# Reciprocals of the second softmax by DMA and ScalarE instead of TensorE, in a two-layer attention tower on one core

## The chip, the core and the metric

One core of a Trainium2 chip. The metric is the device time of one execution in microseconds (us), here the median of three runs. All times below are us unless marked otherwise. TensorE (PE) multiplies matrices, VectorE (DVE), ScalarE (ACT) and GpSimd (POOL) work elementwise, and SyncE (SP) issues DMAs. PEld is TensorE's loading of weights.

## The reference

512 samples have 40 embedding rows each of 32 channels, gathered from 40 tables. Two layers of field attention follow, then a small dense net:

```python
for wq, wk, wv, cw in params:            # two layers
    x0_wk = inputs * wk                  # inputs: (512, 40, 32)
    x0_wv = inputs * wv
    xi_wq = res * wq                     # res: inputs, then the first layer's 200 outputs
    phi = einsum('bfk,bgk->bkfg', x0_wk, xi_wq)
    alpha = softmax(phi, axis=2)         # over the 40 fields f
    x = alpha * transpose(x0_wv, (0, 2, 1))[:, :, :, None]
    out = einsum('bkc,cj->bjk', x.reshape(Bb, Kk, -1), cw[0])
    outs.append(out); res = out
z = concatenate(outs, axis=1).sum(axis=-1)
# then: concat with 16 dense values, 512 relu, 256 relu, 1
```

## The kernel before, in words

Four samples (a quad) times 32 channels fill the 128 partitions, so there are 128 quads, and one turn of a loop per quad. Every engine runs its own list of turns, written out by hand in its `turn(t, ...)`; semaphores tie them together, and an engine does its list strictly in order. In turn t different stages work on different quads. The numbering below is that of the turn: "quad t+4" is done in turn t.

Layer 0 (40 x 40 scores a row): GpSimd makes the factors and the outer product (`make_abc`, `make_phi0`, line 410, quad t+4); VectorE subtracts a bound of the row (`shift0`, line 541, t+4); ScalarE takes the exponential a turn later (`exp_0`, line 644); VectorE sums it and takes the reciprocal (`sum_0`, `rec_0`, lines 477, 484, t+3); GpSimd multiplies twice (`scale_x0`, lines 400, 403, t+3). In the next turn TensorE transposes the result in 13 pieces (`turn_x0`, line 739, t+2), ScalarE copies them out of PSUM (`keep_x0T`, line 605), and TensorE multiplies them with the weights in two groups of 7 and 6 pieces (`out0_of`, line 812; each piece shows as two matmuls). VectorE turns the product into c (`make_c`, line 508), SyncE stores c twice to DRAM and loads it in another order as u (`double_c`, lines 253, 258), and ScalarE makes `xphi` of it (`split_c`, line 634).

Layer 1 (40 x 200 scores a row, five blocks r of eight fields): `phi_of` (line 787) makes the scores of one block in the PSUM tile `pF`, `exp_1` (line 622) takes the exponential into `ex`, and the next block may overwrite `pF` only after that. `sums_of` (line 768) adds up over fields in `pS`; GpSimd adds blocks 0 and 1 first (`add_pair`, line 395). One turn later VectorE takes the reciprocal of `pS` (`rec_1`, line 490, quad t-1), TensorE spreads it over the fields into the two halves of `pR` with matmuls against a 0/1 matrix, in two groups of two samples (`spread_rec`, line 823), and VectorE multiplies `ex` sample by sample (`norm`, line 500, b = 0 to 3). `xsum_of` (lines 835, 840) forms the weighted sum of a sample in `pX`, which shares the PSUM bank `pSX` with `pS`; ScalarE copies it out (`keep_xsum`, line 640), and SyncE writes it to DRAM (`spill`, line 263).

From turn 34 to 129 each turn also does one of 96 steps of the second layer's product for an earlier chunk of 128 samples: SyncE loads a block of x and of weights (`load_step`, lines 270, 274), TensorE transposes (line 752) and multiplies (`contract`, line 800), VectorE adds (`add_z1`). The last chunk's 32 steps and the dense net come after the loop.

The embeddings come in four chunks of 128 samples. The first is gathered ahead of the loop, the other three during the turns that `LOOPS` (line 52) names: GpSimd issues `FETCH` = 5 indirect DMAs (line 344) per two turns, three in the even turn and two in the odd one, over 16 turns a chunk. After each of these stretches TensorE and ScalarE rearrange the chunk (`prepare`), and SyncE writes it to DRAM (`store_rows`, whose wait for the landing shows at line 290, the head of the next loop). SyncE's turn is: `load_er(t+5)`, `load_ea(t+3)`, a step's loads, `double_c(t+2)`, `spill(t-1)`. In the set-up it also copies the weights of the second layer from DRAM to DRAM in 14 DMAs (`turn_cw1`, lines 223, 228).

Of the kernel before, what the change touches and what calls it, by code (L numbers as in the profile page):

```python
# [21 lines left out]
GROUPS = [range(0, 7), range(7, NCH)]  # L22
# [8 lines left out]
FETCH = 5  # L31
LAG = 34
RING = 12

# [10 lines left out]
def step_of(t):  # L45
# [5 lines left out]
LOOPS = [(2, 18, 1, None), (18, 34, 2, None), (34, 50, 3, 0), (50, 66, None, 0), (66, 98, None, 1),  # L51
         (98, 124, None, 2)]
# [21 lines left out]
def cin_tower(nc, ids, tables, dense, wa, wq1, wd, cw0, cw1, w1, b1, w2, b2, w3, consts, x_scratch, out):  # L74
    with ExitStack() as ctx:
# [9 lines left out]
        def dram(name, shape):  # L85
# [3 lines left out]
        c_rows = dram("c_rows", (B, 2, K * G))  # L89
        cw0_gf = dram("cw0_gf", (F, F, G))  # L90
# [11 lines left out]
        spread = sb("spread", [P, KH, P])  # L102
# [31 lines left out]
        rec1 = sb("rec1", [P, G])  # L134
        xsum = sb("xsum", [P, XW])
# [36 lines left out]
            phi_made exp_made pair_made sums_made rec_made rec_spread mult_made x_summed xsum_kept spilled  # L172
# [4 lines left out]
        gathered = [sem(f"gathered_{i}") for i in range(4)]  # L177
        ring_loaded = [sem(f"ring_loaded_{r}") for r in range(RING)]
        N_LOADS, N_TOP = 14, 7
        N_CONST = 12  # L180
# [10 lines left out]
        def _(sp):  # L191
# [58 lines left out]
            def double_c(t):  # L250
                sp.wait_ge(s["c_made"], t + 1)
                for r in range(2):
                    sp.dma_start(c_rows[bass.ds(t * NB, NB), r, :].rearrange("b (k g) -> b k g", k=K), c1[:]
                                 ).then_inc(s["c_stored"], 16)
                if counts(t):
                    sp.wait_ge(s["xphi_made"], t)
# [8 lines left out]
            def load_step(t, chunk):  # L265

                q = t - LAG
                if counts(q):
                    sp.wait_ge(s["step_turned"], q)
                sp.dma_start(xq[:], x_out[bass.ds(q - XB * chunk, 1), chunk * P:(chunk + 1) * P, :].rearrange(  # L270
                    "o b x -> (o b) x")).then_inc(s["step_loaded"], 16)
                if counts(q):
# [27 lines left out]
            loop(19, 32, None)  # L300
            sp.wait_ge(s["spilled"], 16 * 32)
            sp.wait_ge(s["cw1_turned"], 16 * 14)
            loop(33, 34, 0)
            store_rows(2)
            loop(35, 50, 0)
            store_rows(3)
            loop(51, 64, 0)
            sp.wait_ge(s["spilled"], 16 * 64)
# [723 lines left out]
```

## Time and profile before

| | |
|---|---|
| median of three runs | 2956.62 (2954.44 to 2968.44) |
| the profiled execution's own time | 2966.72 |
| its span | 2964.9 |
| granted clock of TensorE, mean of the span | 0.974 |
| busy: PE, PEld, DVE, ACT, POOL | 92%, 73%, 67%, 54%, 79% |
| DMA: bytes, mean rate | 138.37 MB, 47 GB/s |

The profile is of one execution; its span leaves out what lies before the first and after the last instruction, 1.8 us here. Busy shares are means over set-up, three kinds of turn and the end, so they don't tell what a turn waits for. That is read from single turns: an instruction's row has its start, its duration, engine, line and tiles, and in brackets the idle time of its engine ahead of it with the one that ended it.

### The profile page before, as it was taken

What the parts mean: (1) busy time and instruction counts of PE and PEld (TensorE: products, weight loads), DVE (VectorE), ACT (ScalarE), POOL (GpSimd) and SP (SyncE); (2) the same over time, 40 slices, a digit from 0 to 9 for tenths busy, and PEclk for the clock granted to TensorE, in tenths of its full rate; (3) what the DMA queues carried; (4) which work ended last, traced back from release to release, by engine and by line L of the source; (5) the groups of instructions that cost most, each with busy time, mean ns of one, the idle gap of its engine ahead of it and who ended that gap; (6) DMA issues with size and microseconds to landing.
All of it is one profiled execution on the core that took longest, in us unless ns stands there. A gap on an engine that the chain in (4) does not pass through costs nothing.

```text
span 2964.9 us, 104003 instructions
## 1 busy us (share of the span) xinstructions
PE 2726.2 (92%) x43272; PEld 2169.7 (73%) x43272; DVE 1984.3 (67%) x1919; ACT 1593.7 (54%) x1977; POOL 2354.0 (79%) x1444
## 2 busy tenths in 40 slices
PE   0779898899899999999999999999999999999977
PEld 0667777777777777777777777777777877777745
DVE  1356676676667676677777777777777777777630
ACT  1445555555555555565555555555555565655511
POOL 6869888888889888888888888888888888888600
PEclk9899999999999999999999999999999999999979
DMA  3311111111112111121111111111111111111122
GB/s 87 90 44 29 31 27 29 50 26 27 33 31 63 47 44 40 41 67 43 44 45 44 48 42 47 45 43 46 45 47 46 43 45 44 48 43 46 49 69 89
DMA packets 162308, 138.37 MB, mean 47 GB/s; under 512 B 48218, under 2 KB 160794, under 8 KB 162235
## 3 DMA queue, kind: packets, MB, share of 16 engines
q1 hardware_dynamic: 157114, 134.72, 16.2%
q0 software_dynamic: 5120, 2.63, 0.6%
q8 instruction: 51, 0.84, 0.1%
q14 instruction: 23, 0.18, 0.0%
HBM read 89.46 MB, written 55.52 MB: 49 GB/s over the span
## 4 chain that ended last, share of the span: by engine, by line
PE 54%; POOL 27%; issue 8%; ACT 6%; SPq 2%; DMA 1%; DVE 1%; ACTq 0%; POOLq 0%; DVEq 0%
PE pO L812 13%; PE pF L787 12%; PE pSX L835 7%; PE pSX L768 7%; POOL x L403 6%; POOL pair L395 5%; PE pF L739 5%; POOL x L400 5%; POOL x L410 4%; POOL stage L344 4%; PE pR L823 3%; ACT ex L622 2%; PE pSX L840 2%; ACT x L644 1%; PE pO L800 1%
## 5 line engine op out<-in xcount | busy, mean ns | idle before, releaser
L622 ACT ACTIVATE ex<-pF 128x1600 f32<-128x1600 f32 x640 | 967.5, 1512 | 871.3 <-PE pF L787 871.1
L500 DVE TENSOR_TENSOR ex<-ex,pR 128x2000 f32<-128x2000 f32 x512 | 1122.4, 2234 | 188.4 <-PE pR L823 188.4
L787 PE MATMUL pF<-xphi,wphi 32*128 32x200 f32 x10240 | 702.3, 357 | 38.8 <-ACT ex L622 18.4
L812 PE MATMUL pO<-cw_sb,x0T 124*128 124x200 f32 (+1 forms) x3328 | 634.6, 342 | 1.3 <-ACT x0T L609 1.3
L787 PEld LDWEIGHTS pF<-xphi,wphi 32*128 32x128 f32 x10240 | 489.2, 186 | 166.7 <-issue 74.4
L410 POOL TENSOR_TENSOR x<-abc 128x1600 f32<-128x1600 f32 x128 | 368.6, 2880 | 301.8 <-PE pF L739 301.5
L812 PEld LDWEIGHTS pO<-cw_sb,x0T 124*128 124x128 f32 (+1 forms) x3328 | 556.2, 191 | 62.4 <-issue 60.3
L490 DVE RECIPROCAL rec<-pSX 128x200 f32<-128x200 f32 x128 | 180.2, 1408 | 536.4 <-PE pSX L768 536.4
L395 POOL TENSOR_TENSOR pair<-ex 128x1600 f32<-128x1600 f32 x128 | 460.5, 3597 | 29.0 <-ACT ex L622 29.0
L403 POOL TENSOR_TENSOR x<-x,abc 128x1600 f32<-128x1600 f32 x128 | 463.0, 3617 | 10.0
L835 PE MATMUL pSX<-ex,vsel 128*32 128x200 f32 x8192 | 442.2, 335 | 0.0
L400 POOL TENSOR_TENSOR x<-x,rec 128x1600 f32<-128x1600 f32 x128 | 369.4, 2886 | 15.7 <-DVE rec L484 11.2
L768 PE MATMUL pSX<-ex,sel 128*32 128x200 f32 x6144 | 351.8, 348 | 0.3 <-ACT xsum L640 0.3
L372 POOL TENSOR_TENSOR wphi<-a_m,mask 128x1280 f32<-128x1280 f32 x128 | 302.8, 2366 | 23.3 <-PE pF L787 5.2
L739 PE MATMUL pF<-cst,x 128*124 128x128 f32 (+1 forms) x1664 | 228.9, 293 | 78.3 <-POOL x L403 77.8
L835 PEld LDWEIGHTS pSX<-ex,vsel 128*32 128x32 f32 x8192 | 245.5, 111 | 62.3 <-issue 0.5
L823 PE MATMUL pR<-rec,spread 32*128 32x200 f32 x2048 | 244.4, 356 | 26.0 <-DVE rec L490 20.3
L605 ACT COPY x0T<-pF 124x512 f32<-124x512 f32 x384 | 203.5, 593 | 117.9 <-PE pF L739 115.0
L739 PEld LDWEIGHTS pF<-cst,x 128*124 128x124 f32 (+1 forms) x1664 | 201.2, 151 | 82.6 <-issue 74.8
L477 DVE TENSOR_REDUCE sum<-x 128x40 f32<-128x1600 f32 x128 | 232.0, 1812 | 25.6 <-ACT x L644 25.6
L768 PEld LDWEIGHTS pSX<-ex,sel 128*32 128x32 f32 x6144 | 163.9, 111 | 115.9 <-issue 71.5
L541 DVE TENSOR_TENSOR x<-x,pR 128x1600 f32<-128x1600 f32 x128 | 233.1, 1821 | 6.7 <-POOL x L410 2.1
(86 smaller groups left out, 2408.8 us busy)
## 6 DMA issues: line engine op xcount, KB each, us to landing
c_rows<-c SPq DMA_DIRECT2D x256, 100.0 KB
u<-c_rows SPq DMA_DIRECT2D x128, 200.0 KB, 2.4
cwq<-cw_b SPq DMA_DIRECT2D x96, 195.3 KB
x_scratch<-xsum SPq DMA_DIRECT2D x128, 125.0 KB, 2.5
xq<-x_scratch SPq DMA_DIRECT2D x96, 125.0 KB
ex<-cw_b SPq DMA_DIRECT2D x32, 195.3 KB
e_rows<-ekf SPq DMA_DIRECT2D x8, 640.0 KB, 4.0
ea<-e_rows SPq DMA_DIRECT2D x128, 40.0 KB, 1.8
```

What stands on the lines that cost most here:

```text
L395: pool.tensor_tensor(pair[:], ex[:, u, :, 0, :], ex[:, u, :, 1, :], ALU.add).then_inc(s["pair_made"], 1)
L400: pool.tensor_tensor(v, v, rec0[:].unsqueeze(2).to_broadcast([P, F, F]), ALU.mult).then_inc(s["x0_scaled"], 1)
L403: pool.tensor_tensor(v, v, abc[:, u, 2, :].unsqueeze(1).to_broadcast([P, F, F]), ALU.mult).then_inc(s["x0_made"], 1)
L410: pool.tensor_tensor(x0[:, u, :].rearrange("p (g f) -> p g f", f=F), abc[:, u, 1, :].unsqueeze(2).to_broadcast([P, F, F]), abc[:, u, 0, :] ...
L500: dve.tensor_tensor(ex[:, u, b, :, :], ex[:, u, b, :, :], pR[:, b % 2, 0:KH * G].unsqueeze(1).to_broadcast([P, Q, KH * G]), ALU.mult).then ...
L622: nc.scalar.activation(ex[:, u, :, r, :], pF[:, :, 0:KH * G], ACT.Exp).then_inc(s["exp_made"], 1)
L739: ins = pe.transpose(pF[0:n, ch // 4, (ch % 4) * P:(ch % 4 + 1) * P], x0[:, u, ch * ROWS0:ch * ROWS0 + n], ident)
L768: ins = pe.matmul(pS[K * b:K * b + K, :], sel[:, h, :], src, start=(r == 2 and h == 0), stop=(r == Q - 1 and h == KH - 1), skip_group_chec ...
L787: ins = pe.matmul(pF[:, b, h * G:(h + 1) * G], wphi[K * b:K * b + K, u, n:n + P], xphi[K * b:K * b + K, u, h * G:(h + 1) * G], start=True, ...
L812: ins = pe.matmul(pO[:, 0:G], x0T[0:n, ch, :], cw0_sb[0:n, ch, :], start=(ch == 0), stop=(ch == NCH - 1))
L823: ins = pe.matmul(pR[:, b % 2, h * G:(h + 1) * G], spread[K * b:K * b + K, h, :], rec1[K * b:K * b + K, :], start=True, stop=True, skip_gr ...
L835: pe.matmul(pX[K * c:K * c + K, 0:G], w[:, h * Q + c, :], ex[:, u, b, c, h * G:(h + 1) * G], start=False, stop=False, skip_group_check=True)
```

## The change

The reciprocal isn't spread by matmuls any more. SyncE stores it to a DRAM tensor `r_rows`, loads it back four times, once for each sample, each time repeated over the eight groups of 16 partitions, and ScalarE copies each sample's into a half of `pR`. The sums of the last block open TensorE's turn, the fourth weighted sum of a quad moves to the next turn and waits for the next reciprocal, the three other ones are set between other work, layer 0's product comes in three groups of 3, 5 and 5 pieces, VectorE's first sum and reciprocal of layer 0 come right behind `rec_1`, and SyncE's order is new. Gathers are four per two turns over 20 turns a chunk. The diff, cut to its core:

```diff
-GROUPS = [range(0, 7), range(7, NCH)]
+GROUPS = [range(0, 3), range(3, 8), range(8, NCH)]
-FETCH = 5
+FETCH = 4
+COPIES = [(), (0, 1), (2,), (3,), ()]
-LOOPS = [(2, 18, 1, None), (18, 34, 2, None), (34, 50, 3, 0), (50, 66, None, 0), (66, 98, None, 1),
-         (98, 124, None, 2)]
+LOOPS = [(2, 22, 1, None), (22, 34, None, None), (34, 54, 2, 0), (54, 66, None, 0), (66, 86, 3, 1),
+         (86, 98, None, 1), (98, 124, None, 2)]
...
+        r_rows = dram("r_rows", (NB, K * G))
+        rec_bc = sb("rec_bc", [P, NB, KH * G])
...
+            def store_rec(t):
+                sp.wait_ge(s["rec_made"], t + 1)
+                sp.dma_start(r_rows.rearrange("b (k g) -> (b k) g", g=G), rec1[:]
+                             ).then_inc(s["rec_stored"], 16)
+            def load_rec(t):
+                sp.wait_ge(s["rec_stored"], t * 16 + 16)
+                for j in range(NB):
+                    src = r_rows[j].rearrange("(k x) -> k x", k=KL)
+                    sp.dma_start(rec_bc[:, j, :], src.unsqueeze(0).to_broadcast([F8, KL, KH * G])
+                                 ).then_inc(rec_loaded[j], 16)
...
             def turn(t, u, chunk=None):
+                step = chunk is not None and step_of(t + 1)
+                if live(t - 1):
+                    store_rec(t - 1)
+                    load_rec(t - 1)
+                if live(t - 2):
+                    spill(t - 2)
+                if step:
+                    sp.wait_ge(s["spilled"], t * 16 - 16)
+                    load_block(t + 1, chunk)
+                    load_cw(t + 1, chunk)
+                if live(t + 3):
+                    load_ea(t + 3)
+                if live(t + 2):
+                    store_c(t + 2)
                 if live(t + 5):
                     load_er(t + 5)
-                if live(t + 3):
-                    load_ea(t + 3)
-                if chunk is not None and step_of(t + 1):
-                    load_step(t + 1, chunk)
                 if live(t + 2):
-                    double_c(t + 2)
-                if live(t - 1):
-                    spill(t - 1)
+                    load_u(t + 2)
...
-            for t in range(-5, 1):
+            for t in range(-5, 3):
                 turn(t, t % 2)
             turn_cw1()
-            loop(1, 18, None)
+            loop(3, 22, None)
             store_rows(1)
...
             def norm(t, u, b):
-                dve.wait_ge(s["rec_spread"], t * 2 + b // 2 + 1)
+                dve.wait_ge(s["rec_copied"], t * 4 + b + 1)
...
                 if live(t - 1):
                     rec_1(t - 1)
+                if live(t + 3):
+                    sum_0(t + 3, 1 - u)
+                    rec_0(t + 3)
                 if step:
                     add_z1(t, chunk)
                 if live(t - 1):
                     norm(t - 1, 1 - u, 0)
                     norm(t - 1, 1 - u, 1)
-                if live(t + 3):
-                    sum_0(t + 3, 1 - u)
-                    rec_0(t + 3)
...
+            def copy_rec(t, j):
+                if counts(t * 4 + j - 1):
+                    act.wait_ge(s["mult_made"], t * 4 + j - 1)
+                if j == 0:
+                    act.wait_ge(s["phi0_shifted"], min(t + 5, QUADS) if isinstance(t, int) else t + 5)
+                act.wait_ge(rec_loaded[j], t * 16 + 16)
+                nc.scalar.copy(pR[:, j % 2, 0:KH * G], rec_bc[:, j, :]).then_inc(s["rec_copied"], 1)
...
                 for r in range(Q):
                     if live(t):
                         exp_1(t, u, r)
+                    if r == 0 and live(t - 2):
+                        keep_xsum(t - 2)
+                    if live(t - 1):
+                        for j in COPIES[r]:
+                            copy_rec(t - 1, j)
                     if r == 2 and live(t + 1):
                         split_c(t + 1, 1 - u)
...
             def xsum_of(t, u, b):
...
+                if b == NB - 1 and live(t + 1):
+                    pe.wait_ge(s["rec_made"], t + 2)
...
             def turn(t, u, fetched, chunk):
                 step = chunk is not None and step_of(t)
+                if live(t - 1):
+                    sums_of(t - 1, 1 - u, Q - 1)
...
                 if step:
                     turn_step(t)
-                if live(t - 1):
-                    sums_of(t - 1, 1 - u, Q - 1)
+                if live(t - 2):
+                    xsum_of(t - 2, u, 3)
                 if live(t):
                     phi_of(t, u, 0, step)
                 if step:
                     contract(t)
-                if live(t - 1):
-                    spread_rec(t - 1, 0)
+                if live(t + 2):
+                    out0_of(t + 2, 0, step)
                 if live(t):
                     phi_of(t, u, 1)
                 if live(t + 2):
-                    out0_of(t + 2, 0, step)
+                    out0_of(t + 2, 1, step)
                 if live(t):
                     phi_of(t, u, 2)
...
                 if live(t + 2):
-                    out0_of(t + 2, 1, step)
-                if live(t - 1):
-                    spread_rec(t - 1, 1)
+                    out0_of(t + 2, 2, step)
                 if live(t):
                     phi_of(t, u, 3)
                     sums_of(t, u, 2)
...
                     xsum_of(t - 1, 1 - u, 0)
-                    xsum_of(t - 1, 1 - u, 1)
                 if live(t):
                     phi_of(t, u, 4)
                     sums_of(t, u, 3)
+                if live(t - 1):
+                    xsum_of(t - 1, 1 - u, 1)
+                if live(t):
                     sums_of(t, u, 1)
                 if live(t - 1):
                     xsum_of(t - 1, 1 - u, 2)
-                    xsum_of(t - 1, 1 - u, 3)
```

## Rows read from the trace of the kernel before

**Rows 1.** Timeline of VectorE, the reciprocal: start us, us; in brackets idle time before

```profile
152.73 1.41 DVE L490 RECIPROCAL rec<-pSX 128x200 f32<-128x200 f32 x1 [3.41 <-PE pSX L768]
190.38 1.41 DVE L490 RECIPROCAL rec<-pSX 128x200 f32<-128x200 f32 x1 [11.97 <-PE pSX L768]
...
1510.73 1.41 DVE L490 RECIPROCAL rec<-pSX 128x200 f32<-128x200 f32 x1 [3.36 <-PE pSX L768]
1531.40 1.41 DVE L490 RECIPROCAL rec<-pSX 128x200 f32<-128x200 f32 x1 [3.37 <-PE pSX L768]
...
2850.00 1.41 DVE L490 RECIPROCAL rec<-pSX 128x200 f32<-128x200 f32 x1 [6.53 <-PE pSX L768]
```

**Rows 2.** Chain that ended last, a turn without gathers: start us, us, engine, tile

```profile
1502.68 0.68 PE pSX L835 x16
...
1510.74 0.96 PE pF L787 x16
1511.70 0.88 PE pO L800 x4
1512.57 0.88 PE pR L823 x8
...
1514.44 2.57 PE pO L812 x14
```

**Rows 3.** Timeline of GpSimd, the outer product, in turns with gathers

```profile
767.85 2.88 POOL L410 TENSOR_TENSOR x<-abc 128x1600 f32<-128x1600 f32 x1 [2.52 <-PE pF L739]
...
788.91 2.88 POOL L410 TENSOR_TENSOR x<-abc 128x1600 f32<-128x1600 f32 x1 [1.12 <-PE pF L739]
...
811.20 2.88 POOL L410 TENSOR_TENSOR x<-abc 128x1600 f32<-128x1600 f32 x1 [1.12 <-PE pF L739]
```

**Rows 4.** Timeline of VectorE in the turn of rows 2

```profile
1513.50 4.38 DVE L500 TENSOR_TENSOR ex<-ex,pR 128x2000 f32<-128x2000 f32 x2 [0.53 <-PE pR L823]
...
1519.96 0.14 DVE L522 TENSOR_REDUCE ends<-abc 128x1 f32<-128x40 f32 x1
...
1521.05 4.38 DVE L500 TENSOR_TENSOR ex<-ex,pR 128x2000 f32<-128x2000 f32 x2 [0.71 <-PE pR L823]
1525.35 0.36 DVE L508 TENSOR_TENSOR c<-pO,wq_row 128x200 f32<-128x200 f32 x1
...
1526.21 1.82 DVE L541 TENSOR_TENSOR x<-x,pR 128x1600 f32<-128x1600 f32 x1
```

**Rows 5.** Timeline of SyncE, DMA issues of the same turn

```profile
1525.90 1.36 SPq L253 DMA_DIRECT2D c_rows<-c  x2
1530.29 0.36 SPq L258 DMA_DIRECT2D u<-c_rows  x1
1530.90 0.59 SPq L263 DMA_DIRECT2D x_scratch<-xsum  x1
```

**Rows 6.** Page, part 6: DMA issues, KB each, median us to landing

```profile
u<-c_rows SPq DMA_DIRECT2D x128, 200.0 KB, 2.4
...
x_scratch<-xsum SPq DMA_DIRECT2D x128, 125.0 KB, 2.5
```

**Rows 7.** Stretch while cwq lands: us, busy, granted clock, DMA share, GB/s

```profile
1519.40:1519.60 0.20, 0.20 (x3) 0.20 (x2) 0.20 (x1) 0.20 (x2) 0.20 (x1) 1.00 0.31 120
```

**Rows 8.** Page, part 5, and groups by line: busy us, mean ns

```profile
L622 ACT ACTIVATE ex<-pF 128x1600 f32<-128x1600 f32 x640 | 967.5, 1512 | 871.3 <-PE pF L787 871.1
...
L634 ACT ACTIVATE xphi<-u,sgn 128x400 f32<-128x400 f32 x128 | 79.3, 619 | 8.1 <-DMA u<-c_rows 8.1
```

**Rows 9.** SyncE: issues of the weights' DMAs, and a row of its waits

```profile
128.93 13.89 SPq L223 DMA_DIRECT2D cw_b<-cw_dram  x6
142.87 14.23 SPq L228 DMA_DIRECT2D cw_b<-cw_dram  x8
...
SPq L290 <- DMA e_rows<-ekf: 12.9, 3, 4.7
```

**Rows 10.** One microsecond in the gather stretch: TensorE busy, granted clock, DMA

```profile
1079.00:1080.00 1.00, 1.00 (x6) 0.50 0.73 201
```

More of the change, by code:

```diff
@@ L177, in cin_tower @@
         gathered = [sem(f"gathered_{i}") for i in range(4)]
+        rec_loaded = [sem(f"rec_loaded_{j}") for j in range(NB)]
         ring_loaded = [sem(f"ring_loaded_{r}") for r in range(RING)]
         N_LOADS, N_TOP = 14, 7
-        N_CONST = 12
+        N_CONST = 10
         EKF0 = 4
@@ L254, in double_c, with load_u @@
                                  ).then_inc(s["c_stored"], 16)
+            def load_u(t):
                 if counts(t):
@@ L294, in _ @@
             store_rows(0)
-            for t in range(-5, 1):
+            for t in range(-5, 3):
                 turn(t, t % 2)
             turn_cw1()
-            loop(1, 18, None)
+            loop(3, 22, None)
             store_rows(1)
-            loop(19, 32, None)
-            sp.wait_ge(s["spilled"], 16 * 32)
+            loop(23, 32, None)
             sp.wait_ge(s["cw1_turned"], 16 * 14)
-            loop(33, 34, 0)
+            loop(33, 54, 0)
             store_rows(2)
-            loop(35, 50, 0)
+            loop(55, 64, 0)
+            loop(65, 86, 1)
             store_rows(3)
-            loop(51, 64, 0)
-            sp.wait_ge(s["spilled"], 16 * 64)
-            loop(65, 96, 1)
-            sp.wait_ge(s["spilled"], 16 * 96)
+            loop(87, 96, 1)
             loop(97, 122, 2)
-            for t in range(123, QUADS):
+            for t in range(123, QUADS + 1):
                 turn(t, t % 2, 2)
@@ L328, in _ @@
                 load_ring(i, "cw")
-            turn(QUADS, 0, 2)
+            turn(QUADS + 1, 1, 2)
             sp.wait_ge(s["spilled"], 16 * QUADS)
@@ L420, in fetch_some @@
                     pool.wait_ge(s["e2_kept"], EKF0 + done)
-                for f in range(3) if u == 0 else range(3, FETCH):
+                for f in range(u * FETCH // 2, (u + 1) * FETCH // 2):
                     fetch(chunk, i * FETCH + f, stage[:, f, :], s["fetched"])
@@ L456, in _ @@
             dve.tensor_reduce(sgn[:], delta[:, 0:KL], AX_X, ALU.add).then_inc(k, 1)
-            for h in range(KH):
-                dve.tensor_copy(spread[:, h, :].rearrange("p (f k) -> p f k", k=KL),
-                                delta[:, h:K:KH].unsqueeze(1).to_broadcast([P, F8, KL])).then_inc(k, 1)
             dve.wait_ge(k, 4)
@@ L671, in turn @@
                     major_some(u, *fetched)
-                if live(t - 1):
-                    keep_xsum(t - 1)
             def prepare(c):
@@ L813, in out0_of @@
                                     start=(ch == 0), stop=(ch == NCH - 1))
-                if g == 1:
+                if g == 2:
                     ins.then_inc(s["out0_made"], 1)
-            def spread_rec(t, pair):
-                pe.wait_ge(s["rec_made"], t + 1)
-                if pair:
-                    pe.wait_ge(s["mult_made"], t * 4 + 2)
-                for h in range(KH):
-                    for b in range(2 * pair, 2 * pair + 2):
-                        ins = pe.matmul(pR[:, b % 2, h * G:(h + 1) * G], spread[K * b:K * b + K, h, :],
-                                        rec1[K * b:K * b + K, :], start=True, stop=True, skip_group_check=True)
-                ins.then_inc(s["rec_spread"], 1)
             def xsum_of(t, u, b):
```

29 lines of the change are left out of this document (14 added, 15 removed).

## The prediction

> **What bounds the kernel now.** I read the shares of the engines first (the table above): TensorE is the busiest engine. Then I read when VectorE starts the reciprocal of the second softmax, once a turn [rows 1]. From the second to the last it takes 2850.00 - 152.73 = 2697.3 us for 126 turns. Turns without gathers take 20.66 (1510.73 to 1531.40). One turn in the set-up takes 37.65, so 17.0 are lost there. With 78 x 20.66 = 1611.5 for the turns without gathers, 2697.3 - 17.0 - 1611.5 = 1068.8 are left for the 48 turns with gathers: 22.27 each, the three changes of loop among them.
>
> The chain of waits in a turn without gathers is TensorE's own work, one product after the other [rows 2]; what the other engines do lies beside it. In the turns with gathers GpSimd sets the pace. Its lap, from one outer product of layer 0 to the next, is 21.06 with two gathers and 22.29 with three [rows 3]; the mean is 21.68, and the turns take 0.59 more than that, for the changes of loop and for moments like that of [rows 10], where TensorE had 0.50 of its clock, the 1.2 GHz level.
>
> **What the change takes from TensorE.** The two groups of eight matmuls that spread the reciprocal (line 823) go. The first took 0.88 [rows 2]. The second does the same work but runs between the matmuls of the scores, so it gives back between nothing and 0.88. TensorE's turn falls from 20.66 to between 18.9 and 19.8. The fourth weighted sum, the last sums and the groups of layer 0's product only change place: TensorE's work is the same. The `spread` constant and its copies in the set-up are gone, which is worth nothing that shows.
>
> **What takes its place: a loop through the DMA queue.** The first multiplication (`norm`, b = 0) of a turn now waits for: reciprocal, store, load, ScalarE copy. SyncE's queue is in order, and the store stands behind `load_u` of the turn before, which waits for the landing of two stores of c. c is made late in VectorE's turn. So I count a lap from the start of one first multiplication to the next:
> - to the end of `make_c` [rows 4]: first pair 4.38, the three small reductions 0.38 (1519.96 to 1521.05 less the wait of 0.71), 4.30 to the start of c, 0.36; less 0.1 by which neighbours overlap: 9.3. The first sum and reciprocal of layer 0 no longer lie between the pairs; they move into the wait ahead.
> - c's stores are issued 0.19 after that (1525.71 to 1525.90), the load of u 4.39 later, and the next DMA behind u 0.61 later [rows 5]. That is 5.2, and the place where the store of the reciprocal now stands. The reciprocal itself has been ready for over a microsecond by then, since c is made 2.3 ahead of the end of VectorE's turn (1525.71 to 1528.03 [rows 4]) and the reciprocal takes 1.41 [rows 1]: 5.2 - 2.3 - 1.41 = 1.5 lost in the queue.
> - the store to its landing: 2.5, that of the spill, which also follows u by 0.61 and moves 125 KB against 100 [rows 6].
> - the load to its landing: u's 2.4 for the same 128 rows of 1,600 bytes [rows 6], if it is spread over the same engines. If it runs on half of them, add half a microsecond: `cwq` moves 120 GB/s on 0.31 of the 16 engines [rows 7], 24 GB/s each; 205 KB take 0.53 on sixteen and 1.07 on eight. I take 2.9, as the load's source has eight repeats as its outer dimension where u has 128 rows.
> - the copy on ScalarE of 400 columns: between a quarter of an exponential of 1,600, 0.38, and the 0.62 of `split_c`, which has the same shape and a scale operand [rows 8]. I take 0.5, and 0.1 for the two hand-overs.
>
> 9.3 + 5.2 + 2.5 + 2.9 + 0.6 = 20.5. The bounds: 19.9 if both transfers land in 2.4 (below that the next loop holds, so nothing more is gained); 21.6 if the multiplication has in effect to wait until the second load has left the same eight engines, 1.07 later.
>
> The Trainium skill ("DMA: Bandwidth & Descriptors", on how many engines a DMA uses) says that a transfer is spread over the largest number up to 16 that divides the outermost sizes of both sides; that would be eight here. The 0.31 of `cwq`, whose outer size is 125, is five sixteenths and agrees. By that rule the lap is 20.5, without it 20.0.
>
> **The loop through the engines.** The fourth weighted sum waits until VectorE has read the sums, and what follows it on TensorE leads to the slot of the copies on ScalarE: reciprocal 1.41 [rows 1]; weighted sum 0.68 and a quarter of that for its narrow matmuls, 0.85; scores 0.96, contraction 0.88, six of fourteen matmuls of layer 0's product 1.10, scores 0.96 [rows 2]; exponential 1.51, copy 0.5 [rows 8]: 8.2, with hand-overs 8.3. Then VectorE to the end of its turn: 4.38 + 0.38 + 6.98 (1521.05 to 1528.03), less overlap, 11.6 [rows 4]. Together 19.9. So all loops lie between 18.9 and 20.5, and the saved matmuls are mostly given back: 20.5 against 20.66.
>
> **Gathers.** Four in two turns instead of five, over 60 turns instead of 48. Every turn now has the lap with two, 21.06 [rows 3], which is longer than 20.5; with the same 0.59 on top 21.65.
>
> **Moved at no cost,** and what hides it: the store of u's source, `er`, `ea`, the spill and the two loads of a step go past one another in SyncE's queue. SyncE issues 13 DMAs a turn where it had 8; 5 x 0.6 [rows 5] is 3 us of a queue that is mostly waiting. The spill now also has to land before the next step's loads; these have until the next turn. The four loads have left eight engines 2.9 + 3 x 1.07 = 6.1 after their issue, and the spill and a step's load after it take 2.5 each [rows 6]: 11 of a lap of 20. Were that cover gone, the transposes of the step would be late next. The copy of the sums (`keep_xsum`) after the first exponential lies in ScalarE's wait for scores.
>
> **Set-up, changes of loop, end.** SyncE issues fourteen DMAs of cw1 in one go, 128.93 to 157.10 = 28.2 [rows 9]. Before, what stood behind them was for turns ahead, and 17.0 of it showed. Now the store of a reciprocal that is wanted at once stands behind: 28 to 33, I take 30, +13. The three `store_rows` wait 12.9 / 3 = 4.3 each [rows 9] with the store of a reciprocal behind: with their issue 5 each, +15. After the last quad's reciprocal the way to the first multiplication was 1.4 (1512.14 to 1513.50) and is 6: +5.
>
> **Sum.** 66 x 20.5 + 60 x 21.65 = 1353 + 1299 = 2652; with 30, 15 and 5 it is 2702 against 2697: +5 on the profiled execution's 2966.7. That execution stands 10.1 above the median of the runs, 2956.6; on the median's scale the forecast is 2962, +0.2%. About 0.5% is what a measurement of this kernel can tell from no change.
>
> **Rivals.**
> (1) Faster: both transfers land in 2.4 and the loads use all engines, so the loop through the engines holds, 19.9, and TensorE keeps its full clock in the gather turns (half of the 0.59 goes): 66 x 19.9 + 60 x 21.3 + 50 = 2641, -56: 2900. For it: the laps are counted with waits that may overlap. Against: the queue order is fixed by the code.
> (2) Slower, one place: ScalarE's wait for the loaded reciprocal ahead of its third exponential. The four loads share eight engines, and if the second lands late the exponential behind it, the scores and all of VectorE's turn move with it. Price: 21.6 in turns without gathers and, since both loops then meet, 21.9 with them: 66 x 21.6 + 60 x 21.9 + 50 = 2790, +93: 3049. It decides from the point where store and load together take over 5.6 (then the lap passes 20.7).
> (3) Slower through TensorE's clock: in the 60 gather turns TensorE, with less work, waits longer for GpSimd, and comes to 1.2 GHz as in [rows 10]. If it does so in each, scores of 0.96 [rows 2] on the way to the pair sums double: 60 x 0.96 = +58: 3020. The Trainium skill ("TensorE: Matmul & The Clock Gate", Part 1) has the clock fall after idling; the trace has both levels, 0.50 [rows 10] and 1.00 [rows 7].
>
> **How the numbers follow.** Forecast 0.38, (1) 0.32, (2) 0.18, (3) 0.12. The forecast's own case, 2935 to 2990, lies 0.22 within half a per cent, 0.06 below, 0.10 above. So faster 0.06 + 0.32 = 0.38, same 0.22, slower 0.10 + 0.30 = 0.40. The range takes in (1) and, with its price, (2): 2890 to 3050.
>
> **What would show it.** Right: reciprocals 20.5 apart without gathers and near 21.6 with them; SyncE's store of the reciprocal over a microsecond behind the reciprocal's end, at once after u; ScalarE's copies or VectorE's multiplications waiting for a DMA; TensorE with idle time each turn that it hadn't. Wrong: reciprocals about 19.9 apart and copies that never wait for a load (1); waits for the second load of over a microsecond (2); a granted clock near 0.9 in the gather stretches (3); or a store of the reciprocal that doesn't stand behind u.

## The result and the profile after

The changed kernel takes 3140.49 us (median of four runs, 3138.08 to 3145.5) against 2961.35 for the kernel before on the same chip: a ratio of 1.0607, with an interval of 1.0573 to 1.0641. It is 6.1% slower, and outside the range of the prediction. The profiled execution took 3145.5, its span is 3143.7, and TensorE's mean granted clock is 0.96 where it was 0.974.

The reciprocals of [rows 1] are now these (timeline of VectorE, kernel after): three of the set-up, two of a turn with a step alone.

```profile
148.53 1.40 DVE L512 RECIPROCAL rec<-pSX 128x200 f32<-128x200 f32 x1
170.28 1.40 DVE L512 RECIPROCAL rec<-pSX 128x200 f32<-128x200 f32 x1
224.77 1.41 DVE L512 RECIPROCAL rec<-pSX 128x200 f32<-128x200 f32 x1 [0.47 <-PE pSX L802]
...
1507.07 1.40 DVE L512 RECIPROCAL rec<-pSX 128x200 f32<-128x200 f32 x1
1528.63 1.40 DVE L512 RECIPROCAL rec<-pSX 128x200 f32<-128x200 f32 x1
```

The distances between all 128 of them, averaged over the quads of one kind of turn (a kind as the changed kernel has it), give the table that the rest is read by. The last column is (after - before) times the number of turns.

| turns (quads) | before | after | sum of the difference, us |
|---|---|---|---|
| set-up (1 to 3) | 29.2 | 38.1 | +17.8 |
| gathers, no step (3 to 20) | 22.32 | 21.90 | -7.0 |
| neither (23 to 33; gathers before) | 22.79 | 21.25 | -15.4 |
| gathers and a step (35 to 52) | 22.18 | 23.84 | +28.3 |
| gathers and a step (67 to 84; no gathers before) | 20.66 | 24.10 | +58.4 |
| a step alone (55 to 65, 87 to 127) | 20.6 | 21.6 | +51.4 |
| three turns at each change of loop (20, 52, 84) | 21.0 | 26.6 | +49.7 |
| between (33 to 35, 65 to 67) | 21.1 | 22.9 | +7.2 |

Together they are +190 (2697.3 became 2887.5). The time after the last reciprocal fell from 114.9 to 107.7. So all kinds but two lost, the turns with gathers and a step most of all, where the forecast had 21.65.

The page of the kernel after shows a new kind of bound: in the chain's shares by engine (part 4) DMA now leads, and part 5 shows ScalarE's new copies and their wait.

```profile
DMA 23%; PE 17%; issue 17%; DVE 16%; POOL 13%; ACT 6%; SPq 5%; DVEq 1%; ACTq 0%; POOLq 0%
...
L659 ACT COPY pR<-rec_bc 128x400 f32<-128x400 f32 x512 | 250.8, 498 | 146.2 <-DMA rec_bc<-r_rows 144.6
```

Among the largest waits of the kernel after are three that the forecast did not price (us in total, times, longest):

```profile
POOL abc L383 <- DMA er<-e_rows: 426.5, 123, 34.2
DVE sum L499 <- ACT x L675: 397.1, 128, 9.1
...
PEld pO L846 <- DVE z L518: 176.9, 90, 2.5
```

A total of this kind is no cost yet: GpSimd's 426.5 for `er` turned out to be worth 23 us (below). What a wait is worth is read from a lap. First a turn with a step alone, by the chain that ended last (start us, us, what; its pieces under 0.1 and those called issue are left out):

```profile
1504.55 0.29 DVE c L530
...
1505.86 3.72 DMA c_rows<-c
1509.60 0.35 SPq L277
1510.06 2.47 DMA r_rows<-rec
1512.55 3.99 DMA rec_bc<-r_rows
1516.56 0.51 ACT pR L659
...
1527.42 3.68 DMA c_rows<-c
```

This is the loop through the DMA queue as forecast: c, its stores, u, only then the store of the reciprocal, the load, the copy. The store's issue at 1510.06 comes 1.59 after the reciprocal ended (1507.07 + 1.40), where 1.5 was forecast. The lap is 1527.42 - 1505.86 = 21.56, and one term is off: the load landed after 3.99, not 2.9. ScalarE's timeline shows that a second loop meets it there: the exponential of block 1, which has waited 2.66 for TensorE, ends at 1516.63, just as the load lands.

```profile
1515.13 1.50 ACT L644 ACTIVATE ex<-pF 128x1600 f32<-128x1600 f32 x1 [2.66 <-PE pF L821]
```

VectorE's timeline of the same turn shows what TensorE was late for:

```profile
1510.36 1.82 DVE L499 TENSOR_REDUCE sum<-x 128x40 f32<-128x1600 f32 x1 [1.89 <-ACT x L675]
...
1512.54 0.30 DVE L518 TENSOR_TENSOR z<-z,pO 128x200 f32<-128x200 f32 x1
1517.09 2.24 DVE L522 TENSOR_TENSOR ex<-ex,pR 128x2000 f32<-128x2000 f32 x1 [4.25 <-ACT pR L659]
```

The first sum waits 1.89 for ScalarE's exponential of layer 0, and `add_z1` (L518) stands behind the sum. The first group of layer 0's product waits for `add_z1`, and block 1 of the scores stands behind this group. From the reciprocal to the multiplication it is 1517.09 - 1507.07 = 10.02.

Then the turn with gathers and a step, by the same chain:

```profile
1851.29 1.65 PE pF L773 x13
...
1853.98 1.45 ACT x L675
1855.45 1.83 DVE sum L499
...
1857.62 0.31 DVE z L518
1857.98 1.28 PE pO L846 x6
1859.27 0.93 PE pF L821 x16
1860.22 1.52 ACT ex L644
1861.81 3.62 POOL pair L420
...
1867.81 2.90 POOL x L425
1870.78 3.61 POOL x L428
...
1874.51 3.03 PE pF L773 x13
...
1878.36 1.56 ACT x L675
```

No DMA is in it. The exponential of layer 0 (L675) releases VectorE's first sum; `add_z1` (L518) stands behind that sum; the first group of layer 0's product (L846) waits for `add_z1`, since both use the bank `pO`; block 1 of the scores (L821) stands behind this group; its exponential releases GpSimd's pair sum, behind which stand the two gathers (L369) and the scalings; the transposes, ScalarE's copies and the next exponential of layer 0 follow: 1853.98 to 1878.36, 24.38. Two of the moves make this loop together: `add_z1` behind the first sum, and the first group ahead of block 1. GpSimd's own lap with two gathers, 21.06 [rows 3], is shorter.

This lap holds a fall of TensorE's clock as well: behind 1.82 of idle time the transposes (L773) at 1874.51 took 3.03, and those a turn before, at full clock, 1.65. Two turns from reciprocal to reciprocal, the second with the fall (us, then busy us of PE, PEld, DVE, ACT and POOL with their instructions, granted clock, DMA share, GB/s):

```profile
1850.50:1873.70 23.20, 19.37 (x321) 15.26 (x321) 15.32 (x16) 14.35 (x21) 19.18 (x13) 1.00 0.30 81
1873.70:1898.28 24.58, 20.77 (x321) 16.65 (x321) 15.33 (x17) 14.19 (x19) 19.18 (x13) 0.93 0.28 77
```

Of the 34 turns of quads 35 to 52 and 67 to 84, the 17 at full clock take 23.18 to 23.30, and 16 with a stretch at 0.50 (1.2 GHz) take 24.43 to 24.72; quad 82 takes 27.38 and is left out of such counts here and below. So the loop itself is 23.2, and the clock adds 1.3 in about every other turn, some 21 us in all.

### The profile page after: what moved, and what is told of

Same layout as the page of the kernel before. It is cut to its first block, busy times and chain, and to the rows that moved or that the text cites. A ratio compares the mean times of both kernels' runs of the same rounds, so it can differ in the third digit from the quotient of the medians.

```text
span 3143.7 us, 102425 instructions
## 1 busy us (share of the span) xinstructions
PE 2595.7 (83%) x41224; PEld 2038.4 (65%) x41224; DVE 1967.8 (63%) x1917; ACT 1820.1 (58%) x2501; POOL 2353.3 (75%) x1444
## 4 chain that ended last, share of the span: by engine, by line
DMA 23%; PE 17%; issue 17%; DVE 16%; POOL 13%; ACT 6%; SPq 5%; DVEq 1%; ACTq 0%; POOLq 0%
DVE ex L522 11%; DMA rec_bc<-r_rows 8%; DMA c_rows<-c 7%; DMA r_rows<-rec 5%; PE pF L821 4%; PE pF L773 3%; PE pO L846 3%; POOL x L428 3%; DVE sum L499 3%; PE pSX L802 3%; POOL pair L420 3%; POOL x L425 2%; ACT x L675 2%; SPq L270 2%; PE pSX L861 2%
## 5 line engine op out<-in xcount | busy, mean ns | idle before, releaser
L846 PE MATMUL pO<-cw_sb,x0T 124*128 124x200 f32 (+1 forms) x3328 | 675.9, 348 | 152.5 <-DVE z L518 151.2
L821 PE MATMUL pF<-xphi,wphi 32*128 32x200 f32 x10240 | 625.4, 359 | 118.5 <-ACT ex L644 115.9
L846 PEld LDWEIGHTS pO<-cw_sb,x0T 124*128 124x128 f32 (+1 forms) x3328 | 558.0, 192 | 251.0 <-DVE z L518 176.9
L821 PEld LDWEIGHTS pF<-xphi,wphi 32*128 32x128 f32 x10240 | 426.1, 187 | 241.0 <-ACT ex L644 193.1
L861 PE MATMUL pSX<-ex,vsel 128*32 128x200 f32 x8192 | 457.1, 342 | 50.1 <-DVE rec L512 43.7
L499 DVE TENSOR_REDUCE sum<-x 128x40 f32<-128x1600 f32 x128 | 233.0, 1820 | 397.1 <-ACT x L675 397.1
L773 PE MATMUL pF<-cst,x 128*124 128x128 f32 (+1 forms) x1664 | 245.5, 307 | 140.2 <-POOL x L428 140.0
L861 PEld LDWEIGHTS pSX<-ex,vsel 128*32 128x32 f32 x8192 | 262.0, 112 | 145.8 <-issue 62.0
L383 POOL TENSOR_TENSOR abc<-er,w_row 128x40 f32<-128x40 f32 x128 | 34.4, 269 | 427.1 <-DMA er<-e_rows 426.5
L802 PE MATMUL pSX<-ex,sel 128*32 128x200 f32 x6144 | 343.9, 342 | 8.2 <-ACT e_f L613 8.1
L659 ACT COPY pR<-rec_bc 128x400 f32<-128x400 f32 x512 | 250.8, 498 | 146.2 <-DMA rec_bc<-r_rows 144.6
L773 PEld LDWEIGHTS pF<-cst,x 128*124 128x124 f32 (+1 forms) x1664 | 213.6, 158 | 145.9 <-issue 137.9
```

The source lines that it names most:

```text
L499: dve.tensor_reduce(sum0[:], x0[:, u, :].rearrange("p (g f) -> p g f", f=F), AX_X, ALU.add).then_inc(s["sum0_made"], 1)
L773: ins = pe.transpose(pF[0:n, ch // 4, (ch % 4) * P:(ch % 4 + 1) * P], x0[:, u, ch * ROWS0:ch * ROWS0 + n], ident)
L802: ins = pe.matmul(pS[K * b:K * b + K, :], sel[:, h, :], src, start=(r == 2 and h == 0), stop=(r == Q - 1 and h == KH - 1), skip_group_chec ...
L821: ins = pe.matmul(pF[:, b, h * G:(h + 1) * G], wphi[K * b:K * b + K, u, n:n + P], xphi[K * b:K * b + K, u, h * G:(h + 1) * G], start=True, ...
L846: ins = pe.matmul(pO[:, 0:G], x0T[0:n, ch, :], cw0_sb[0:n, ch, :], start=(ch == 0), stop=(ch == NCH - 1))
L861: pe.matmul(pX[K * c:K * c + K, 0:G], w[:, h * Q + c, :], ex[:, u, b, c, h * G:(h + 1) * G], start=False, stop=False, skip_group_check=True)
```

## The experiments

Lengths of turns below are means over the quads of the table: *gathers* (no step), *neither*, *both* (35 to 52; 67 to 84 where named) and *step alone* (87 to 126). Experiments 1 to 9 are one execution each, 10 to 12 medians of four. The kernel before that ran beside them took 2954.6 to 2960.8 in the median.

**1. `add_z1` first.** The kernel after, with one order of VectorE undone:

```diff
+                if step:
+                    add_z1(t, chunk)
                 if live(t + 3):
                     sum_0(t + 3, 1 - u)
                     rec_0(t + 3)
-                if step:
-                    add_z1(t, chunk)
```

> Of the changed kernel, only VectorE's add_z1 goes back ahead of layer 0's sum and reciprocal. Theory (order on VectorE: the product of layer 0 waits for add_z1, which now waits behind a sum that waits for ScalarE's exponential): turns with gathers and steps fall from 23.9 (mean of 23.2 and 24.6) to 22.0-22.4, as those without steps; turns without gathers stay at 21.4-21.5, held by the DMA loop; in all 3140 to about 3070. Rival (the 0.9 MB of DMA a turn slows everything): within 15 us of 3140. Rival (TensorE's clock makes the gather turns long): within 15 us, every other gather turn still 24.6.

Measured: 3072.65, 68 less. *Both* fell from 23.84 to 22.85 and *step alone* from 21.6 to 21.25. The sum is as expected, but not its parts, so that it came out is in part luck: *both* fell by less, and *step alone* moved too. At full clock *both* takes 21.6 (10 turns, 21.58 to 21.63) where it took 23.2; but 23 turns now hold a stretch at 0.50 and take 23.1 to 23.8, where 16 did before, and that keeps the mean up. So the wait of `add_z1` is real, and behind it lie the clock and, with a step alone, a second loop of nearly that length.

**2. The store of the reciprocal ahead of the load of u.** The kernel after; the load of u moves to the next turn, between the store and the loads of the reciprocal:

```diff
                     store_rec(t - 1)
+                if live(t + 1):
+                    load_u(t + 1)
+                if live(t - 1):
                     load_rec(t - 1)
...
-                if live(t + 2):
-                    load_u(t + 2)
```

> Only the load of u moves: from the end of SyncE's turn to between the store and the loads of the reciprocal in the next turn, so that the store no longer stands behind the landing of c. Theory (loop through the queue holds the turns that have neither gathers nor steps): these 12 turns fall from 21.4 to 20.0-20.6; the turns with steps stay near 21.3-21.5, as the loop through add_z1 is as long; in all 3110 to 3130. Rival (DMA traffic is the cost, not the order): no turn changes by over 0.2. If the store in the queue were the whole cost, 60 us and more would go.

Measured: 3106.21. *Neither* fell from 21.25 to 20.31; *step alone* only from 21.6 to 21.44, *both* not at all (23.89). The queue's loop holds the turns with neither; where a step is there, another loop of nearly the same length stands beside it, as at ScalarE's copy above.

**3. `er` ahead of the stores of c.** The kernel after; GpSimd's 426.5 us of waiting have the load of `er` as releaser, which stands behind c's stores in SyncE's new order:

```diff
+                if live(t + 5):
+                    load_er(t + 5)
                 if live(t + 2):
                     store_c(t + 2)
-                if live(t + 5):
-                    load_er(t + 5)
```

> Only the load of er moves back ahead of the stores of c. Theory (GpSimd's lap in gather turns is longer because er lands late): GpSimd's wait for er, 426 us in all, goes; the 20 gather turns without steps fall from 22.0 to 21.1-21.4; gather turns with steps change little, because GpSimd then waits for the exponential of block 1; in all -15 to -25, 3115 to 3125. If er alone made the gather turns long, -100 and more.

Measured: 3117.66, 23 less. GpSimd's wait in the list of waits of this kernel:

```profile
POOL abc L383 <- DMA er<-e_rows: 47.4, 7, 26.5
```

379 us of waiting gone are worth 23 us of time. *Gathers* falls from 21.90 to 21.16, which is 13 us over its 17 turns; *both* doesn't fall (23.92), GpSimd only waits elsewhere there. At full clock *gathers* takes 21.1 in either kernel: what differs is that 7 of the 17 turns hold a stretch at 0.50 in the kernel after (23.0 each) and one here. So most of what the late `er` costs there comes through TensorE's clock, and experiment 9 bears that out: there `er` is late as before and the clock full, and *gathers* takes 21.38.

**4. The gathers alone.** The kernel before, with nothing but the new pace of gathers:

```diff
-FETCH = 5
+FETCH = 4
-LOOPS = [(2, 18, 1, None), (18, 34, 2, None), ...
+LOOPS = [(2, 22, 1, None), (22, 34, None, None), (34, 54, 2, 0), ...
```

> The kernel before with nothing but the gathers changed: four per two turns over 20 turns a chunk, rec spread by TensorE as before. Theory: GpSimd's lap with two gathers, 21.06 to 21.4, in 60 turns and 20.66 in the others; 48 x 22.27 + 18 x 20.66 ... in the prediction's terms 60 x 21.3 + 66 x 20.66 = 2642 against 2680: 2910 to 2930, faster by 1 to 1.7%. Rival (gathers spread over more turns cost as much as they save): 2950 to 2970.

Measured: 2926.14. By the kinds of the table, turns with gathers take 21.06 to 21.24 and those without 20.4 to 20.7; the three at each change of loop take 22.5. This part of the change is a gain of 1.1% (experiment 11).

**5. The same loads on more engines.** The kernel after, with loads of the same size that have 128 rows as outer dimension:

```diff
-                    src = r_rows[j].rearrange("(k x) -> k x", k=KL)
-                    sp.dma_start(rec_bc[:, j, :], src.unsqueeze(0).to_broadcast([F8, KL, KH * G])
+                    src = c_rows[0:NB, :, :].rearrange("b s (k x) -> (b s k) x", k=KL)
+                    sp.dma_start(rec_bc[:, j, :], src
                                  ).then_inc(rec_loaded[j], 16)
```

> Of the changed kernel, the four loads of the reciprocal read 128 different rows of c_rows (the first quad's) in place of 16 rows repeated eight times: the same 205 KB each into the same place, but with 128 as the outer size on both sides. So it leaves out the right reciprocals; the waits are the same. Theory (the load landed later than I took because it runs on half of the engines): the first load lands in 2.4-3.0 instead of 3.7-4.0, turns with neither gathers nor steps fall from 21.25 to 20.2-20.7, those with steps little (21.6 to 21.3-21.5, the loop through add_z1), in all 3095 to 3130. Rival (the landing is late because of the amount of data or of the DRAM write just ahead): no turn changes by over 0.2.

Measured: 3105.67, *neither* 20.05, *step alone* 21.35, *both* 23.88. In its chain the first load lands after 2.35 to 2.97, mostly 2.5 to 2.6:

```profile
1493.99 2.54 DMA rec_bc<-c_rows
```

With the form of the change it was 3.36 to 4.19, and 3.72 to 4.02 in most turns. The stretches of half a microsecond while the loads run (columns as above) show why; first the kernel after, then this one:

```profile
1518.00:1518.50 0.50, 0.50 (x4) 0.50 (x4) 0.50 (x1) 0.50 (x2) 0.50 (x1) 1.00 0.51 144
```

```profile
1495.50:1496.00 0.50, 0.50 (x16) 0.26 (x8) 0.00 (x0) 0.00 (x0) 0.50 (x1) 1.00 0.98 330
```

The load with eight repeats outermost keeps 0.51 of the 16 DMA engines busy, the one with 128 rows 0.98. By the rule of the Trainium skill ("DMA: Bandwidth & Descriptors", "Why a DMA increments its semaphore by 16 and not by 1", on how many engines a DMA uses) the former runs on eight engines, and the trace agrees. So the form of the load costs what the forecast lacked, over a microsecond; the forecast had given it half a microsecond. The two loads also differ in that one reads rows just written and repeats them; what of the price that makes was not measured apart.

**6. The three orders undone together** (edits 1, 2 and 3 on the kernel after).

> All three orders undone at once: add_z1 ahead of layer 0's sum, the store of the reciprocal ahead of the load of u, er ahead of c. The reciprocals still go by DMA and ScalarE, with the same traffic. Theory (three orders, each on another loop): turns without gathers 20.2-20.6, with gathers 21.1-21.6, set-up and changes of loop as in the changed kernel but for the queue: 2915 to 2955. Rival (traffic or TensorE's clock): what one order gave is taken back elsewhere, over 3000.

Measured: 2991.70, a miss by 37. *Step alone* is 20.51 and *neither* 19.69, as expected; neither edit 1, 2 nor 5 alone had brought the former below 21.25, so two loops of some 21.4 did stand beside each other there. But *both* stays at 22.53 (22.82 in quads 67 to 84). TensorE's timeline in two of these turns, the transposes:

```profile
1694.89 1.63 PE L774 MATMUL pF<-cst,x 128*124 128x128 f32 x13 [1.85 <-POOL x L429]
1716.47 2.38 PE L774 MATMUL pF<-cst,x 128*124 128x128 f32 x13 [1.88 <-POOL x L429]
```

After the second wait they take 2.38, and a stretch of two microseconds (us, TensorE's busy time and matmuls, clock, DMA share, GB/s) shows half the clock just then:

```profile
1718.00:1720.00 2.00, 2.00 (x18) 0.50 0.47 126
```

**7. TensorE's spread in the new order.** The kernel after without store, loads and copies; the matmuls of before spread the reciprocal:

```diff
-                    store_rec(t - 1)
-                    load_rec(t - 1)
...
-                        for j in COPIES[r]:
-                            copy_rec(t - 1, j)
...
                     contract(t)
+                if live(t - 1):
+                    spread_rec(t - 1, 0)
...
                     out0_of(t + 2, 2, step)
+                if live(t - 1):
+                    spread_rec(t - 1, 1)
```

> The changed kernel with its new orders and gathers, but the reciprocal spread by TensorE as before: no store, no loads, no copies. Theory (the DMA way costs its loop in turns without gathers, the set-up's stall and part of the changes of loop; the order of add_z1 costs the gather turns with steps whichever way the reciprocal goes): turns without gathers 20.7-21.3, gather turns with steps still 23.0-23.9, set-up 16 less, in all 3040 to 3090. Rival (all of the loss is in the DMA way): 2930 to 2960.

Measured: 3081.65. *Both* is 23.82, the same as with the DMAs (23.84): there the orders hold, not the transfers. The way through DRAM thus costs 59 us as the kernel stands; by stretches 32 in the set-up, 27 at the changes of loop and 17 in the turns with neither, while *step alone* is 0.4 longer without it. That last is a miss: 22.0 where 20.7 to 21.3 was expected, so the orders alone hold those turns as well. Two more numbers miss: the set-up gives back twice the 16 that was expected, and *neither* falls to 19.57, below that range.

**8. and 9. TensorE kept busy.** In turns with gathers, seven products of 128x128 that nobody reads, ahead of the transposes: once on kernel 6, once on the kernel after.

```diff
+                if fetched is not None:
+                    for i in range(7):
+                        pe.matmul(pF[:, i % NB, 0:P], ident, ident, start=True, stop=True)
```

> The kernel with the three orders undone, and in its 60 gather turns TensorE does seven products nobody reads (128 x 128, into the free score tile, about 1.6 us) in the time in which it waits for GpSimd ahead of the transposes. Theory (what keeps its gather turns with steps at 22.5-22.8 is TensorE's clock: every other turn it idles 1.9 us and then runs at 0.50): granted clock of the gather stretch 1.00 in place of 0.95, these turns 21.2-21.6, in all 2935 to 2960. Rival (the DMA way or ScalarE's copies hold these turns): no faster, or slower by the added work, 2990 to 3040.

> The changed kernel itself with the same seven products in its gather turns. Theory (there the order of add_z1 sets the lap, and the clock only adds to every other turn): gather turns with steps 23.9 to 23.2-23.4, all alike, in all -20 to -40: 3100 to 3120. Rival (the clock is most of the loss): 21.5 and 3040. Rival (no part of it): 3140 or over.

Measured: 2949.44 on kernel 6, 42 less *with more work*, and 3130.6 on the kernel after, 10 less than a median whose four executions lie 7 apart, and a miss. The stretch of 1700 to 1980 (busy us of PE, PEld, DVE, ACT and POOL with their instructions, granted clock, DMA share, GB/s), kernel 6 first, then with the products:

```profile
1700.00:1980.00 280.00, 249.20 (x3901) 195.51 (x3901) 187.21 (x183) 174.45 (x245) 234.44 (x148) 0.95 0.29 84
```

```profile
1700.00:1980.00 280.00, 265.42 (x4249) 212.05 (x4245) 194.06 (x191) 178.14 (x254) 240.10 (x151) 0.99 0.29 84
```

On kernel 6 the clock goes from 0.95 to 0.99 in this stretch, and *both* falls from 22.53 to 21.61, which is what its turns at full clock took without the products (21.57 to 21.67). On the kernel after the clock stays at 0.96 and *both* at 23.83: 13 turns still hold a stretch at 0.50, elsewhere in the turn. Only *gathers*, where no such stretch is left, falls from 21.90 to 21.38. So this run doesn't take the clock's price out of the changed kernel; it is read from its own turns above, 1.3 in about every other one.

**10. Two orders undone with TensorE's spread** (edits 1 and 3 on kernel 7).

> The reciprocal spread by TensorE, with the change's new place of the last sums and the fourth weighted sum, its three groups and its gathers, but add_z1 ahead of layer 0's sum and er ahead of c as before. Theory (the orders on VectorE and SyncE were the loss, the new order on TensorE is not): turns without gathers and steps 19.6, with steps 20.3-20.7, gather turns 21.1-21.4, set-up 65 to the fourth reciprocal: 2895 to 2925, as fast as the gathers alone or faster by up to 1%. Rival (the new order on TensorE needs the DMA way to pay): 2930 to 2980.

Measured: 2929.84, ratio 0.9906 (0.989 to 0.9923). *Step alone* is 20.57: the two orders explain what was missed in 7. *Both* is 21.96 and *gathers* 22.13, over the 21.4 of the theory. In *gathers* it is the start of the loop (30.2 and 26.0 in the first two turns) and the clock: every fourth turn holds a stretch at 0.50 and takes 22.5 to 22.6, the others 20.6 to 21.1. The chain in a turn of *both* kind (quads 67 to 84) shows what holds those:

```profile
1698.18 3.59 POOL pair L404
...
1710.86 1.63 PE pF L748 x13
...
1712.71 0.81 PE pSX L846 x16
...
1713.70 0.95 PE pF L796 x16
1714.65 0.88 PE pO L809 x4
1715.53 0.88 PE pR L832 x8
1716.40 1.21 PE pO L821 x6
1717.62 0.93 PE pF L796 x16
...
1718.57 1.52 ACT ex L631
...
1720.16 3.59 POOL pair L404
```

The clock is full here (the transposes take 1.63). From pair sum to pair sum it is 21.98, through TensorE: the transposes, the fourth weighted sum (L846), block 0, the contraction, the spread, and again the first group of layer 0's product (L821) ahead of block 1. Kernel 1 at full clock has the same loop, with `add_z1` where the spread stands here.

**11. The gathers alone again.** Kernel 4, median of four.

> The kernel before with only the new gathers again, timed: 2926 as in the single look, 1.0 to 1.4% faster than before.

Measured: 2926.11, ratio 0.989 (0.9874 to 0.9907).

**12. The first group behind block 1 again,** on kernel 10.

```diff
-                if live(t + 2):
-                    out0_of(t + 2, 0, step)
                 if live(t):
                     phi_of(t, u, 1)
                 if live(t + 2):
+                    out0_of(t + 2, 0, step)
                     out0_of(t + 2, 1, step)
```

> The kernel of the run before last (reciprocals spread by TensorE, add_z1 ahead of the first sum, er ahead of the stores of c; 2929.8) with one more order undone: the first group of layer 0's product (out0, 3 pieces) stands behind block 1 of the scores again, ahead of the second group. Theory: in turns with gathers and a step the lap is a loop that this group closes: pair sum 3.6, two gathers 2.2, two scalings 6.5, transposes 1.9, fourth weighted sum 1.0, scores of block 0 0.95, contraction 0.88, spread 0.88, the group 1.2, scores of block 1 0.93, exponential 1.5, hand-overs 0.4: 22.0, as measured. Without the group it is 20.8, less than GpSimd's own 21.06, so these 34 turns fall from 22.0 to 22.2 to between 21.1 and 21.4, and turns with steps alone stay at 20.5 to 20.7: 2890 to 2905. Rival: the turn's order there is not what holds it (the clock, or exponentials behind a later group): these turns stay at 21.9 or more, 2925 to 2940.

Measured: 2903.41 (2901.8 to 2907.11), ratio 0.9807 (0.9789 to 0.9824): the fastest kernel of the study. *Both* falls from 21.96 to 21.07, and in quads 67 to 84 from 22.21 to 21.36; *neither* rises from 19.24 to 20.24, so there the place ahead of block 1 had paid. GpSimd's pair sums no longer wait (its timeline, with no bracket, where each waited 0.78 or 0.85 in kernel 10):

```profile
1706.03 3.60 POOL L404 TENSOR_TENSOR pair<-ex 128x1600 f32<-128x1600 f32 x1
...
1727.09 3.61 POOL L404 TENSOR_TENSOR pair<-ex 128x1600 f32<-128x1600 f32 x1
```

They are 21.06 apart, GpSimd's own lap [rows 3]. So the place of this group was what held *both*. What is left of the change in this kernel is the pace of the gathers, the last sums at the head of TensorE's turn, the later fourth weighted sum, three groups instead of two, and the orders of VectorE and SyncE but for the two places undone. Against kernel 11, which has the gathers alone, its 126 turns take nearly the same (2653.6 to 2656.7); the rest of its gain lies ahead of the second reciprocal and after the last, and which of the moves gives it wasn't tried.

## Why the prediction was wrong

**"Moved at no cost" failed.** The prediction said that the first sum and reciprocal of layer 0 "move into the wait ahead". They did, but `add_z1` moved behind them, and the sum waits for an exponential of layer 0 that comes late (397.1 us in all). The prediction looked at what covers the moved work on VectorE, and not at what is queued behind it and who waits for that: TensorE's first group of layer 0's product, and behind it block 1 of the scores and GpSimd. Experiment 1 puts 68 us on it. The groups of layer 0's product were taken to "only change place"; experiment 12 shows that the first one's new place is worth 26 us by itself, even with TensorE's work unchanged.

**The loop through the engines lacked that wait.** Its 19.9 has the first group as 1.10 of work between two blocks of scores, with nothing ahead of it to wait for, and comes to 8.3 from the reciprocal to the first multiplication. In the turn shown this takes 10.02, since the group waits for `add_z1` and so for ScalarE. Where the queue's loop is out of the way (experiment 2), turns with a step alone are 21.44; with `add_z1` first as well (experiment 6) they are 20.51.

**Gathers: the lap was right, its carrier wrong.** GpSimd's lap with two gathers is 21.06 in experiments 4, 11 and 12. Of the 0.59 on top 0.27 was needed: with the changes of loop the 60 turns of kernel 4 average 21.33. The forecast took it that nothing longer would stand beside it. With a step the loop through `add_z1` did: 23.84 and 24.10 against the forecast's 21.65, of which 23.2 is the loop at full clock.

**`er` "past one another" failed too,** at a smaller price: 23 us by experiment 3, 13 of them in the turns with gathers and no step. The forecast had counted SyncE's issues, and not that `er` is now issued only when c has been made, which its stores wait for: GpSimd waited for it in 123 turns, and in 7 with the order undone.

**The loop through the DMA queue: right but for one term.** Of 9.3 + 5.2 + 2.5 + 2.9 + 0.6 the trace confirms all but the fourth: the store landed after 2.04 to 2.50, the copy takes 0.498, and the queue loses 1.59. The load was mis-sized: 3.72 to 4.02 in most turns instead of 2.9. That turns 20.5 into 21.3 to 21.6; 21.25 and 21.56 were measured.

**Set-up, changes of loop, end.** The distance across the set-up's DMAs is 54.49; less a turn of 21.25 that is 33.2 lost, against 17.0 before and a forecast of 30. SyncE's issues of the kernel after show the store of a reciprocal, which was ready at 171.7, behind the fourteen:

```profile
173.19 13.64 SPq L227 DMA_DIRECT2D cw_b<-cw_dram  x6
186.87 13.99 SPq L232 DMA_DIRECT2D cw_b<-cw_dram  x8
201.09 1.62 SPq L257 DMA_DIRECT2D r_rows<-rec  x1
```

The changes of loop cost more than the 5 each: the DMAs add 12.4, 6.6 and 8.0 there (kernel after against kernel 7). The end gained 7 where +5 was forecast. Kernel 7, with the new orders and no transfers, has 102.4 after the last reciprocal against 114.9 before, and kernels 4 and 11, with the gathers alone, 118.0 and 116.1; so the gain goes with the orders, though which of them gives it wasn't tried.

**The rivals.** (1) fell. (2) had its point of decision right: store and load together take 6.46 (over 5.6), a second copy waited 0.9 for its load in the turn shown, and turns without gathers take the 21.6 that it named. But the load that sets the chain is the first one, and with gathers it gave 21.9 where 23.9 was measured. (3), TensorE's clock, was there in part: 1.3 in each of 16 turns with gathers and a step and 1.9 in each of 7 without a step, some 34 us where 58 was priced for a fall in all 60; where the orders had been undone it cost 42 (experiments 6 and 8). The one loop over several engines that was priced passes neither `add_z1` nor GpSimd, and no rival had one that does; that is where the prediction's range ended too early.

## What to carry to other kernels

When an instruction moves in a hand-written order, follow not only what it waits for but every semaphore that the instructions behind it release, around to where the loop closes, and compare the lap with the one that sets the pace now; two loops of equal length hide each other, so undo them together before a part is called free. A large total of waiting is not a cost: 379 us of one wait went for 23 us of time. A small factor that is spread by matmuls may be cheaper than a way through DRAM, whose store and load (6 us in this kernel) stand in a queue whose order joins them to everything else.

## What the hardware showed that was not expected

- A load of 205 KB that repeats 16 rows eight times landed 3.4 to 4.2 us after its issue where it stands first, and loads of this kind kept 0.51 of the DMA engines busy. Of 128 different rows the first load of the same size landed after 2.35 to 2.97 with up to 0.98 of the engines, and u's 128 rows after 2.5.
- TensorE fell to 0.50 of its clock in a kernel where it was busy for 249.20 of the 280 us of the stretch: right behind waits of 1.9 us for GpSimd, and not in every turn (in the kernel after a fall behind 1.82 and none behind 1.87); with seven unread products more in each turn with gathers the kernel was 42 us faster. The Trainium skill ("TensorE: Matmul & The Clock Gate", Part 1) has the clock fall after idling; the trace agrees in that the falls shown stand behind a wait; that work which nobody reads can pay for itself is what experiment 8 adds.
